# The residual of a graph-network block: x copied to the output and added to by the scatter, h in x's buffer, b2 put into PSUM ahead of layer 2

### Which function is being tuned?

```python
# x [6250, 256], edge_attr [106250, 96], dst sorted, W1 [608, 1024], W2 [1024, 256], u [8, 64]
h    = maximum(layernorm(x), 0)
out1 = segment_sum(edge_attr, dst);  cnt = segment_sum(1, dst)
out2 = segment_max(edge_attr, dst), 0 where cnt == 0
out3 = out1 / maximum(cnt, 1)
z    = concatenate([h, out1, out2, out3, u[0]], axis=1)
y    = relu(z @ W1 + b1) @ W2 + b2
out  = x + (y + h)
```

### Which lines change?

SP copies the whole of x to the output in DRAM (6.4 MB), once the edge rows of group 0 have landed. The first scatter waits for that copy, and every scatter is now an indirect DMA with addition, so that the x of the residual comes from the output itself. ScalarE writes h over x in `xr`, and the transposes of the columns below 256 read `xr`. ScalarE copies b2 into the PSUM banks of layer 2 (`preload`), and the first matmul of a bank adds to it instead of starting it; three banks that have held other things are first started by one matmul each (`clear`). `residual`, two additions on VectorE per pair of tiles, is gone; the addition in `output` stays.

```diff
+            sp.wait_ge(ell_in[0], ell_count(0))
+            sp.dma_start(out.rearrange("(r n) d -> r (n d)", n=STEP), x.rearrange("(r n) d -> r (n d)", n=STEP)).then_inc(out_init, 16)
...
             def scatter(b):
+                if b == 0:
+                    pool.wait_ge(out_init, 16)
...
-                                            bounds_check=N - 1, oob_is_err=False).then_inc(stored[b % XS], 16)
+                                            bounds_check=N - 1, oob_is_err=False, compute_op=ALU.add).then_inc(stored[b % XS], 16)
...
             def norm(b, k):
-                old = before_in_slot(b, k)
                 if k == 0:
                     act.wait_ge(ln_done, b + 1)
-                    if b:
-                        act.wait_ge(xb_done, b)
-                if old is not None:
-                    act.wait_ge(trans_done, old + 1)
-                act.activation(cat[:, k, 0:D], xr[:, b % XS, k, :], ACT.Relu, ...)
+                act.activation(xr[:, b % XS, k, :], xr[:, b % XS, k, :], ACT.Relu, ...)
+
+            def preload(b, j):
+                if b < NB and 2 * j < width(b):
+                    w = min(2, width(b) - 2 * j)
+                    if b == 0:
+                        act.wait_ge(c_in, 64)
+                    if (b, j) in CLEARED:
+                        act.wait_ge(y_clear, CLEARED.index((b, j)) + 1)
+                    elif b >= 2 and (b, j) != (2, 1):
+                        act.wait_ge(evac_done, evac_count(b - 2, j))
+                    act.activation(ybank(b, 2 * j)[:, 0:w * D]..., b2b[:, None, :].broadcast_to([P, w, D]), ACT.Copy).then_inc(y_init, 1)
...
             mask(1, 1, 2)
+            preload(0, 0)
             relu(1)
...
             means(1)
+            preload(1, 0)
             relu(6)
...
+                    if m == 3:
+                        preload(b, 0)
+                        preload(b, 1)
...
-                    pe.transpose(trans_bank(b, k)[:, ks(c)], cat[:, k, ks(c)], ident[:, :])
+                    pe.transpose(trans_bank(b, k)[:, ks(c)], (xr[:, b % XS, k, ks(c)] if c * P < D else cat[:, k, ks(c)]), ident[:, :])
...
+            def clear(b, j):
+                if b == 0:
+                    pe.wait_ge(bias_set, 1)
+                else:
+                    pe.wait_ge(loT_done, t_of[0 if b == 1 else 1][1] + 1)
+                pe.matmul(ybank(b, 2 * j)[:, :], w1h[:, 0, 0:P], w1h[:, 0, 0:4 * P], start=True, stop=True).then_inc(y_clear, 1)
...
                 if m == 0:
-                    if b >= 2:
-                        pe.wait_ge(evac_done, evac_count(b - 2))
+                    pe.wait_ge(y_init, evac_count(b))
...
-                                  start=(m == 0 and j % 2 == 0 and wt is w2h), stop=False, skip_group_check=True)
+                                  start=False, stop=False, skip_group_check=True)
...
+                if C in (0, 1, HC):
+                    clear(*CLEARED[min(C, 2)])
...
-            def residual(b):
-                n = width(b)
-                dve.wait_ge(h_done, t_of[b][-1] + 1)
-                for j in range(0, n, 2):
-                    w = min(2, n - j)
-                    last = V.tensor_tensor(out=xr[:, b % XS, j:j + w, :], in0=xr[:, b % XS, j:j + w, :], in1=cat[:, j:j + w, 0:D], op=ALU.add)
-                last.then_inc(dve_step, 1)
-                dve.wait_ge(dve_step, next(step))
-                for j in range(0, n, 2):
-                    w = min(2, n - j)
-                    last = V.tensor_tensor(out=xr[:, b % XS, j:j + w, :], in0=xr[:, b % XS, j:j + w, :], in1=b2b[:, None, :].broadcast_to([P, w, D]), op=ALU.add)
-                last.then_inc(xb_done, 1)
...
-                dve.wait_ge(xb_done, b + 1)
+                dve.wait_ge(h_done, t_of[b][-1] + 1)
...
-            residual(0)
...
-            residual(1)
...
-                    if m == 6 and n:
-                        residual(b)
                     if m == 7:
                         in_low(b, 2)
```

More of the change, by code:

```diff
@@ L203, in gnn_block @@
     l1_done, hi_done, lo_done, l2_done = S("l1_done"), S("hi_done"), S("lo_done"), S("l2_done")
-    xb_done, evac_done = S("xb_done"), S("evac_done")
+    out_init, y_clear, y_init, evac_done = S("out_init"), S("y_clear"), S("y_init"), S("evac_done")
     g_in, g_used, g_upd, g_done, g_out, gt_in, gt_used = (S(n) for n in
@@ L245, in gnn_block @@
     assert width(0) == width(1) == 2 and len(groups) > 2 and g_of[1] == [1]
+    CLEARED = [(0, 0), (1, 0), (3, 1)]
+    assert width(0) <= 2 and width(1) <= 2 and width(2) > 2 and width(3) > 2
     def trans_at(b, k):
@@ L451, in norm @@
             def norm(b, k):
-                old = before_in_slot(b, k)
                 if k == 0:
                     act.wait_ge(ln_done, b + 1)
-                    if b:
-                        act.wait_ge(xb_done, b)
-                if old is not None:
-                    act.wait_ge(trans_done, old + 1)
-                act.activation(cat[:, k, 0:D], xr[:, b % XS, k, :], ACT.Relu, bias=off[:, b % 2, k:k + 1], scale=rs[:, b % 2, k:k + 1]).then_inc(h_done, 1)
+                act.activation(xr[:, b % XS, k, :], xr[:, b % XS, k, :], ACT.Relu, bias=off[:, b % 2, k:k + 1], scale=rs[:, b % 2, k:k + 1]).then_inc(h_done, 1)
+            def preload(b, j):
[7 more added lines that the diff above has]
+                        act.wait_ge(evac_done, evac_count(b - 2, j))
+                    act.activation(ybank(b, 2 * j)[:, 0:w * D].rearrange("p (j d) -> p j d", d=D), b2b[:, None, :].broadcast_to([P, w, D]), ACT.Copy).then_inc(y_init, 1)
             def means(g):
```

### Where does the old version spend its time?

One profiled execution on the slowest core, in us unless ns is written; L12 is line 12 of the kernel. 1 busy time (PEld: TensorE's weight loads), 2 busy tenths in 40 slices (PEclk: granted clock), 3 DMA queues, 4 the chain that ended last, 5 costly groups with the idle time before them and its releaser, 6 DMA issues.

```text
span 560.5 us, 8965 instructions
## 1 busy us (share of the span) xinstructions
PE 496.2 (89%) x3098; PEld 451.3 (81%) x3098; DVE 465.0 (83%) x901; ACT 349.6 (62%) x947; POOL 254.1 (45%) x253
## 2 busy tenths in 40 slices
PE   0099986989999898869999999999999999999991
PEld 0049885889999898869888888888888888888991
DVE  4988879898989899899999989989989989792220
ACT  1964682858677685666766667567566885644230
POOL 2456334343453728376374670862834806102021
PEclk9998997999999999998999999999999999999997
DMA  2856234444352626545245451561442515001010
GB/s 99 275 140 185 102 130 124 154 146 141 110 206 55 223 79 195 187 159 213 72 138 200 158 193 42 170 222 62 158 174 73 163 34 175 20 0 39 1 39 19
DMA packets 18837, 71.13 MB, mean 127 GB/s; under 512 B 4571, under 2 KB 5755, under 8 KB 18776
## 3 DMA queue, kind: packets, MB, share of 16 engines
q0 software_dynamic: 15408, 65.72, 35.5%
q1 hardware_dynamic: 3378, 4.79, 2.9%
HBM read 64.09 MB, written 6.85 MB: 127 GB/s over the span
## 4 chain that ended last, share of the span: by engine, by line
PE 60%; DVE 15%; ACT 9%; DMA 5%; issue 5%; POOL 4%; POOLq 0%; DVEq 0%; ACTq 0%
PE l1ps L607 23%; PE l1ps L611 12%; PE yps L625 11%; PE yps L629 6%; DVE work L834 5%; ACT work L438 4%; DMA work<-in_edge_attr,idx 3%; PE l1ps L614 3%; PE tps L590 3%; DVE work L823 3%; POOL work L335 2%; ACT cat L407 2%; POOL out_y L349 2%; PE yps L636 1%; DMA work<-in_dst 1%
## 5 line engine op out<-in xcount | busy, mean ns | idle before, releaser
L335 POOL DMA_INDIRECT work<-in_edge_attr,idx x98 | 121.6, 1241 | 189.0 <-DVE cat L834 144.3
L834 DVE TENSOR_TENSOR work<-work 128x768 f32<-128x768 f32 (+14 forms) x174 | 151.4, 902 | 1.0
L447 ACT ACTIVATE hff<-l1ps,b1e 128x512 f32<-128x512 f32 (+2 forms) x120 | 72.8, 606 | 116.8 <-PE l1ps L614 113.3
L438 ACT ACTIVATE work<-work,mk 128x96 f32<-128x96 f32 x419 | 118.1, 367 | 30.4 <-DMA work<-in_edge_attr,idx 30.4
L607 PE MATMUL l1ps<-inh,w1h 128*128 128x512 f32 (+2 forms) x480 | 115.5, 362 | 5.1 <-ACT hh L449 4.3
L611 PE MATMUL l1ps<-inl,w1h 128*128 128x512 f32 (+2 forms) x480 | 112.1, 356 | 0.2 <-DVE inl L923 0.2
L607 PE MATMUL l1ps<-inh,w1l 128*128 128x512 f32 (+2 forms) x480 | 111.9, 355 | 0.0
L919 DVE TENSOR_TENSOR hl<-hff,hh 128x512 fp32r<-128x512 f32 (+2 forms) x120 | 71.5, 596 | 46.5 <-ACT hh L449 40.8
L349 POOL DMA_INDIRECT out_y<-xr,oidx x49 | 69.9, 1427 | 76.4 <-DVE xr L950 62.4
L625 PE MATMUL yps<-w2h,hh 128*128 128x256 f32 x392 | 99.5, 284 | 0.0
L625 PE MATMUL yps<-w2l,hh 128*128 128x256 f32 x392 | 98.4, 281 | 0.0
(11 more groups left out here) (161 smaller groups left out, 488.2 us busy)
## 6 DMA issues: line engine op xcount, KB each, us to landing
work<-in_L_gnn_W SPq DMA_DIRECT2D x2, 1024.0 KB, 6.2
work<-in_edge_attr,idx POOLq DMA_INDIRECT x98, 5.2
xr<-in_L_gnn_W SPq DMA_DIRECT2D x1, 1024.0 KB, 11.2
xr<-in_x,nid POOLq DMA_INDIRECT x49, 3.9
out_y<-xr,oidx POOLq DMA_INDIRECT x49, 2.7
work<-in_dst SPq DMA_DIRECT2D x1, 415.0 KB
dstp<-in_dst SPq DMA_DIRECT2D x1, 415.0 KB
hff<-in_L_gnn_W SPq DMA_DIRECT2D x3, 128.0 KB, 7.5
```

The lines of the kernel that those rows point to most:

```text
L335: pool.indirect_dma_start(out=ell[g % 2][:, at:at + kk * F], out_offset=None, in_=edge, in_offset=bass.IndirectOffsetOnAxis(ap=idx[:, a + ...
L438: last = act.activation(es[g % 2][:, at * F:(at + 1) * F], ell[g % 2][:, src:src + F], ACT.Copy, scale=mk[:, a + j, e:e + 1])
L447: act.activation(hf[C % 2][:, 0:cols], l1ps[C % 2][:, 0:cols], ACT.Relu, bias=b1e[:, m:m + 1])
L834: return V.tensor_tensor(out=slots(buf, n, per, 0, size // 2) if out_ is None else out_, in0=slots(buf, n, per, 0, size // 2), in1=slots(b ...
```

### How long did it take before?

| what | value |
|---|---|
| time, median of 3 (lowest to highest) | 563.13 us (562.35 to 564.21) |
| the profiled execution's own time | 562.3 us |
| its span in the profile | 560.5 us |
| busy over the span: PE, DVE, ACT, POOL | 496.2, 465.0, 349.6, 254.1 us |
| PE, DVE, ACT busy in 120 to 520 us | 386.83, 359.25, 266.19 of 400 us |
| PE, DVE, ACT busy in 80 to 90 us | 4.77, 9.18, 4.72 of 10 us |
| share of the 16 DMA engines in 40 to 60, 60 to 70, 70 to 80, 80 to 90 us | 0.60, 0.10, 0.54, 0.01 |
| data moved in 40 to 60 us | 188 GB/s |
| mean granted TensorE clock | 0.981 of full speed |

### What was predicted before the run?

Bound by TensorE from 120 to 520 us (busy 386.83 of 400), before that by waits through VectorE, ScalarE and edge gathers. Terms -2.3 + 0.6 - 5 + 3 + 1 = -2.7 gave 560.4 us; predicted 560.0, 8 in 10 between 553 and 568.

### Did it help?

The edit cost 2.6% of the run time.

| | before | after |
|---|---|---|
| time, median of 8 (lowest to highest) | 563.17 us (562.35 to 565.66) | 578.27 us (576.6 to 580.22) |
| ratio, 95% interval | | 1.0259 (1.0237 to 1.028) |
| span of the profiled execution | 560.5 us | 576.1 us |

The kernel became 2.6% slower, about 15 us (15.1 by the medians, 14.6 by the ratio). These are lines of the page after: the busy times, the DMA queues (packets, MB, share of 16 engines), and what answers to the earlier trace rows.

What follows compares the result with a forecast made beforehand.

Steps and rivals of the forecast that it cites:

- the gathers land some 3 us later: Start of the kernel: edge gathers of groups 1 and 2 share DMA engines with the copy, delaying the chain, +3 us.
- The first scatter, the other thing that the prediction feared the copy would hold back: After the early copy: the first scatter and the gathers behind it might be held back, giving about 567 us.
- +1 us for the last scatter: End of the kernel: the last scatter, now also reading the output, lands later than its 2.7 us, estimated +1 us.
- -5 us, half of TensorE's wait for VectorE goes: Steady part: TensorE's transposes wait 10.0 us for VectorE's low part; without `residual` half goes, -5 us.
- -2.3 us in the start: Start of the kernel: `residual` stands in the chain twice, for batches 0 and 1; removing it gives -2.3 us.
- +0.6 us for a preload: Start, on ScalarE: two preloads of 0.6 us each are added, one of which should hit the chain, +0.6 us.
- The strongest way to a slower kernel: Early copy: it holds back the first groups' gathers by 10 us instead of 3, giving about 567 us.

### Why was the prediction wrong?

**The main cause.** The change moves 6.4 MB from x to the output at 38 us, in 128 packets of 50,000 bytes, on the DMA engines that at that time bring the edge rows of the second and third groups of tiles. Those gathers landed after 14.7 to 20.8 us instead of 4.3 to 5.5, ScalarE stood 12.5 us waiting for them, and since masks, trees and the next gathers follow one from another in the start of the kernel, the delay stayed to the end: 11.4 us at the output of the first batch, 14.0 at the last. With this copy alone added to the old kernel the time rose by 11.7 us (ratio 1.0207), of the 15 us that the whole change costs. Moved in two halves to 60 and 78 us, 22 and 40 us later, where the DMA engines had been nearly idle (share 0.10 from 60 to 70 us and 0.01 from 80 to 90), the same copy cost nothing that can be told (kernels with storing scatters: ratio 0.999, 0.9971 to 1.0008, with it, and 0.9987, 0.9962 to 1.0012, without any). Left at its place but cut into ten DMAs with packets of 5,000 bytes, it made ScalarE wait 3.4 us, and the whole changed kernel came to 1.0087 instead of 1.0259.

These are the lines of the changed kernel for the gathers issued between 38 and 60 us:

```profile
who waited for it (us, times):
  ACT work L448: 12.5, 1
...
DMA to landing us min/median/max: 14.7/17.8/20.8
```

**The step that failed first: "the gathers land some 3 us later".** The prediction let the gathers and the copy share the engines, and gave no working for the 3 us. They do not share evenly. Between 40 and 60 us the engines moved 5.85 MB for the copy and 0.53 MB for the gathers' queue, which had moved 3.74 MB in the same stretch without the copy. A packet of 50,000 bytes held its engine 2.3 us, one of the gathers (4,096 to 7,680 bytes) 0.2 to 0.4 us. The copy itself was faster than forecast, 24.3 us for 6.4 MB instead of 40, and the gathers did not visibly slow it: moved to emptier stretches, its halves took 13.6 and 13.0 us. With packets of 5,000 bytes, 0.22 us each, 4.62 MB of the copy and 2.93 MB of the gathers went through in the same 20 us, the gathers took 10.0 to 11.6 us, and the output of the first batch came 2.1 us late: the 3 us of the prediction would have been a fair size for that kernel. The first scatter, the other thing that the prediction feared the copy would hold back, did not wait for it: the copy had landed at 62.5 us and the scatter started at 107.4.

The Trainium skill, "DMA: Bandwidth & Descriptors", section "Queues, rings and completion order", says that each DMA engine takes turns between the queues with work and changes over only at packet boundaries. The two runs agree in kind: with 50,000 bytes a packet the gathers took 14.7 to 20.8 us, with 5,000 bytes 10.0 to 11.6. Whether the profile's packet is the page's packet no run here shows.

**A part that the prediction did not have: the clock.** These windows of the changed kernel (PE, PEld, DVE, ACT, POOL busy, granted clock, DMA share, GB/s) show TensorE without any work, and the granted clock at half of full speed, 1.2 instead of 2.4 GHz, when the work comes back. The row below them is the first matmul after the pause, with the idle time before it, 10.34 us:

```profile
60.00:64.00 4.00, 0.00 (x0) 0.00 (x0) 0.00 (x0) 0.00 (x0) 0.19 (x1) 0.95 0.88 296
64.00:68.00 4.00, 0.00 (x0) 0.00 (x0) 1.17 (x5) 1.98 (x8) 0.00 (x0) 0.50 1.03 408
68.00:72.00 4.00, 2.98 (x14) 2.98 (x15) 1.30 (x2) 4.00 (x14) 0.00 (x0) 0.50 0.44 164
```

```profile
69.03 1.22 PE L630 MATMUL l1ps<-inh,w1h 128*128 128x256 f32 x4 [10.34 <-ACT hh L459]
```

Eight matmuls that take 0.93 us at full clock took 2.08 us at 69.03 us, four took 0.85 instead of 0.47, and the group of eight behind them 1.16 instead of 0.93. Added up over the pieces from 69.03 to 74.61 us of the chain (2.08, 0.85, 0.21, 0.85, 0.43 and 1.16 us, against 0.93, 0.47, 0.12, 0.47, 0.24 and 0.93) that is 2.4 us. It fits the step from 8.9 us behind at the masks (66.3 for 57.4 us) to 11.4 us at the next transposes (84.85 for 73.47 us), though the chain of the kernel before took another way between them, and no run holds the clock up beside late gathers. With the small packets TensorE's idle time before the matmuls that follow the masks was 2.77 us, and the granted clock stayed 1.00 from 60 to 72 us. The Trainium skill, "TensorE: Matmul & The Clock Gate", section "What's actually happening", has the same two levels and a fall to the lower one when the array is idle; this trace agrees, at 0.50 after the pause.

**"+1 us for the last scatter" was too small, and missed the other scatters.** A scatter that adds took GpSimd at least 1.55 us instead of 0.98, and 3.9 us to land instead of 2.7. Two kernels that differ in the addition alone took 564.46 us (storing) and 568.22 us (adding): 3.8 us. About 1.6 us of it is the end, where the last two scatters stand one behind the other and the last has to land. The rest, by the traces, lies in the middle: in the batches up to 300 us three scatters stand ahead of the edge gather for which the chain waits, and the gather was issued 1.5 us later in the cycle that I read. How much of these 1.5 us per cycle stays is read from single traces and is uncertain: from the output of batch 3 to that of batch 7, storing kernels took 137.2 to 138.4 us and adding ones 138.8 to 140.3, but the kernel before, which stores as well, took 135.7. The prediction looked at the landing of the last scatter and not at what GpSimd's own order puts behind each.

**"-5 us, half of TensorE's wait for VectorE goes" was wrong.** With the change's work on the engines and neither copy nor addition, the kernel took 0.9987 (0.9962 to 1.0012) of the time before. VectorE lost 30 us of work, and between 120 and 520 us TensorE's wait for its low parts went only from 10.0 to 9.8 us. That wait was not made by the additions in front of it: VectorE's waits for ScalarE's high parts grew instead, from 16.7 to 32.7 us for the hidden layer and from 11.8 to 18.5 us for the transposed input. From 300 to 520 us TensorE was busy all but 0.2 us in the kernel before and all but 0.3 us in the changed one; before 300 us, as the chain of waits shows it, the pauses come from the cycle of gather, mask, tree, next gather.

**"-2.3 us in the start" was mostly wrong.** The additions of `residual` did stand in the chain, and they did go. But with neither copy nor addition in the scatters, the chain ran through another branch that was 0.6 us shorter, an edge gather that landed at 77.6 us and the masks behind it: the tree of the next group started at 81.31 instead of 81.91 us. Removing a link of a chain is worth no more than the distance to the next chain.

**"+0.6 us for a preload" was not measured alone.** A preload took 0.60 us, as estimated, but in the run with neither copy nor addition the preloads are in, and the sum of all that the engines do differently is -0.1%, with 0.25% to either side.

**The sum.** The forecast was -2.7 us. What the runs give is 11.7 for the copy as placed, 3.8 for adding in the scatters, and -0.7 (0.13% of 563, within noise) for all the rest, 14.8 us together, where 15.1 were measured by the medians and 14.6 by the ratio. The strongest way to a slower kernel that the prediction named, gathers held back by 10 us, is what happened, but its 567 us were still 11 short: the engines' part gave back 0.7 us and not 6.7, the scatters' addition cost 3.8 and not 1, and the copy 11.7 and not 10.

### What carries over to other kernels?

A bulk copy that nobody waits for can still be the slowest thing in a kernel: before placing one, look at which small transfers are in flight at that moment, put it where the DMA share is low, or, as far as one run shows, keep its packets about as large as theirs. A DMA that adds is dearer than one that stores on the queue that issues it, so count what stands behind it there. And before paying for time on a busy engine, check that the engine's own waits do not simply grow by what it is spared.

### What did the runs show of the hardware that I had not expected?

- With 128 packets of 50,000 bytes beside them, gather DMAs took 14.7 to 20.8 us to land instead of 4.3 to 5.5; with packets of 5,000 bytes and the same total, 10.0 to 11.6.
- DRAM to DRAM, 6.4 MB landed in 24.3 us beside the gathers, 263 GB/s of copied data. A packet of 50,000 bytes held its DMA engine 2.3 us, one of 5,000 bytes 0.22 us.
- An indirect scatter of 128 rows of 1,024 bytes that adds took GpSimd at least 1.55 us instead of 0.98 and landed in 3.9 instead of 2.7 us. The software queue's packets rose from 15,408 to 20,112 for the same 65.72 MB.
- After 10.3 us without matmuls the granted clock was 0.50, and the matmuls in the chain took 2.4 us longer before it came back.
